# Two buffers instead of three for the high halves, each given back after its two matmul passes, and eight raw buffers instead of seven

## The chip, the cores and the metric

The kernel is one program that runs on all 8 NeuronCores of a Trainium2 chip. The metric is the device time in microseconds (us) of the slowest core; lower is better. No data goes from core to core: each core computes the output rows of its own 1,250 nodes and recomputes for itself what it needs of the others.

## What is computed

Two graph layers over 10,000 nodes with 128 features, each followed by a layer norm of the residual:

```python
def layer0(x, item, adj):            # adj is 10000 x 10000, fp32
    h = item @ W_item.T + b_item
    return relu(adj @ h + x @ W_user.T + b_user)

def layer1(x1, adj):
    msg = x1 @ W + B
    sens = exp(-(1.0 / adj - 1.0) ** 2 / 0.5)
    return where(adj < 1.0, sens, 0.0) @ msg

x1  = layernorm(x + layer0(x, item, adj))
out = layernorm(x1 + layer1(x1, adj))
```

The second layer of a core needs x1 of all nodes, so each core computes the whole first layer, `adj @ h` over all 10,000 x 10,000 entries (400 MB of fp32, read by every core), and the second layer for its own 1,250 rows alone.

## The kernel before

**Tiles and units.** The source nodes are cut into 79 tiles of 128 (some of 98 and 46 rows). The target nodes are cut into 8 blocks of 1,024 columns, a ninth of 558, and the core's own 1,250. The adjacency comes in 427 **units**, numbered by `x`. A **main unit** is two tiles of one block, 128 x 2048 fp32, 1 MB. An **own unit** is one tile of the core's own 1,250 columns, 128 x 1250, 0.6 MB. Within a block of 40 main units, an own unit comes after about every fifth main one, so that a usual round is one own and five main units. (In the ninth block main units are three tiles, 128 x 1674.)

**The way of a unit.** SyncE loads it into `raw[x % RAW]` (L522). ScalarE (ACT) copies it, rounded to fp32r, into `high[x % HALVES]` (L664). VectorE (DVE) writes `raw - high` over the raw buffer, as `low[x % RAW]` (L827). TensorE (PE) makes three passes, each of 4 matmuls of 512 columns for a main unit: L879 multiplies the high half by `feat_high`, L883 the high half by `feat_low`, L888 the low half by `feat_high`. The last matmul of the third pass counts up `multiplied`.

**Who waits for whom.** PE waits for `high_ready` ahead of its first pass and for `low_ready` ahead of its third. DVE waits for `high_ready`. With RAW = 7, SyncE issues the load of unit x when `multiplied` says that unit x-7 is done. With HALVES = 3, ACT writes the high half of unit x when unit x-3 is done with all its three passes (L663).

**The second layer in between.** From an own unit the second layer's weights are made: a mask on DVE (L822) in the loop step of the own unit, ahead of that unit's low half; then Ln (L657) two steps later, Exp (L653) three steps later, a square four steps later on ACT (L649) for every second tile or three steps later on DVE (L811) for the others, and a last Exp (L641 or L644) five steps later. In each loop step ACT does this work ahead of the step's high half, and DVE its own ahead of the step's low half. PE applies the weights in fp32 (L923, 6 instructions) after a later unit, usually the next own one.

**At the end of a block** ACT reads the sums out of PSUM (L612), which stands in its order behind the high half of the second unit after the block's last. DVE adds x (L740); PE transposes (L935), DVE takes the statistics (L749, L753, L757), ACT and DVE compute the reciprocal deviation (L616, L620, L764 to L770), PE makes the product with the message weights (L946) and DVE the messages (L779). All engines run in program order, by a plan worked out on the host (`place_stages`); between engines there are semaphores only.

Item features (`y<-item_t` and the like) come by the GpSimd queue in the first two blocks, and PE makes 79 tiles of features (L858) from them.

Of the kernel before, what the change touches and what calls it, by code (L numbers as in the profile page):

```python
# [9 lines left out]
WEIGHT_BUFFERS = 3  # L10
# [219 lines left out]
def two_graph_layers(nc, adj, x_t, item_t, w_item_t, w_user_t, w_msg, b_item, b_user, b_msg, out):  # L230
# [7 lines left out]
    TILES, TILE, BLOCKS, UNITS, CHUNKS = pl.TILES, pl.TILE, pl.BLOCKS, pl.UNITS, pl.CHUNKS  # L238
# [2 lines left out]
    OWN_TILES = len(pl.own_tiles)  # L241
    EPS = 1e-5
    TINY = 2.0 ** -60
    RAW, HALVES, WBUFS, MSGS, ITEMS = 7, 3, WEIGHT_BUFFERS, 16, 3
    SLOT = 2 * WIDE
    LAST = BLOCKS - 1

# [3 lines left out]
    with ctx:  # L251
        def sb(name, shape, dtype=F32):
            return ctx.enter_context(nc.sbuf_tensor(name, shape, dtype))
# [4 lines left out]
        def sem(name):  # L258
            return ctx.enter_context(nc.semaphore(name))
# [8 lines left out]
        feat_low = sb("feat_low", [P, TILES, D], F32R)  # L268
# [50 lines left out]
        def sums_own(layer, j):  # L319

            wide = pl.OWN_PARTS[j][1]
            if j < 2:
                return (first_own if layer == 1 else second_own)[j][:, 0:wide]
            return both_own[:, 0:wide] if layer == 1 else both_own[:, HALF:HALF + wide]
# [16 lines left out]
        raw_loaded = [sem(f"raw_loaded{i}") for i in range(RAW)]  # L341
        high_ready = sem("high_ready")
        low_ready = sem("low_ready")
        multiplied = sem("multiplied")
        applied = sem("applied")

        weights_loaded = {u: sem(f"weights_loaded{u}") for u, (kind, _, _) in enumerate(pl.uses) if kind == "reread"}
        weights_stored = [sem(f"weights_stored{i}") for i in range(WBUFS)]
        masked = sem("masked")
# [43 lines left out]
        def width(x):  # L393
            b = pl.units[x][0]
            return OWN if b is None else pl.WIDTH[b]

        def area(x):

            tiles = pl.units[x][1]
            return pl.PAD[tiles[0]], len(tiles) * width(x)  # L400

        def pieces(x):

            b = pl.units[x][0]
            if b is None:
                return [(sums_own(1, j), at, wide) for j, (at, wide, _) in enumerate(pl.OWN_PARTS)]
            return [(stream[j][:, 0:wide], at, wide) for _, j, at, wide, _ in pl.chunks[2 * b:2 * b + 2]]
# [6 lines left out]
        def wait_raw(eng, i):  # L414
            eng.wait_ge(raw_loaded[i % RAW], (i // RAW + 1) * 16)
# [36 lines left out]
        def message(t):  # L452
            return msg[0:TILE[t], made_at[t] % MSGS, :]
# [24 lines left out]
        def turned_bank(n):  # L478
            return stream[n % 2] if n >= CHUNKS - 2 else spare

        def product_bank(n):
            return first_own[0] if n == CHUNKS - 1 else spare

        def y_of(n):
            return y_last if pl.chunks[n][0] == LAST else y
# [98 lines left out]
        def _(act):  # L584
# [9 lines left out]
            for x in range(pl.LAST_X):  # L594
# [8 lines left out]
                for n in pl.stage("sums", x):  # L603
                    b, j, at, wide, _ = pl.chunks[n]
# [17 lines left out]
                for _ in pl.stage("own_sums", x):  # L622
# [4 lines left out]
                    for j in (2, 0, 1):  # L627
                        at, wide, _ = pl.OWN_PARTS[j]
# [30 lines left out]
                if x < UNITS:  # L659
                    rows, cols = area(x)  # L660
                    wait_raw(act, x)
                    if x >= HALVES:
                        act.wait_ge(multiplied, x - HALVES + 1)  # L663
                    nc.scalar.activation(high[x % HALVES][0:rows, 0:cols], raw[x % RAW][0:rows, 0:cols], ACT.Copy).then_inc(high_ready, 1)  # L664

            act.wait_ge(applied, TILES)
# [1 line left out]
            for j in (2, 0):  # L668
                at, wide, _ = pl.OWN_PARTS[j]
# [175 lines left out]
        def _(pe):  # L845
# [19 lines left out]
            for x in range(pl.LAST_X):  # L865
                if x < UNITS:
                    b, tiles = pl.units[x]
                    wide_all = width(x)
                    starts = x == (pl.first_own_unit if b is None else pl.block_start[b])
                    stops = x == (pl.last_own_unit if b is None else pl.block_end[b])  # L870
                    move_high, move_low = high[x % HALVES], low[x % RAW]
                    pe.wait_ge(high_ready, x + 1)
                    if x <= pl.block_end[0]:
                        pe.wait_ge(feat_low_ready, max(group_of[t] for t in tiles) + 1)
                    for i, t in enumerate(tiles):
                        for j, (acc, at, wide) in enumerate(pieces(x)):
                            if b is not None and b > 0 and starts and i == 0:
                                pe.wait_ge(sums_out, 2 * (b - 1) + j + 1)
                            nc.tensor.matmul(acc, feat_high[0:TILE[t], t, :], move_high[0:TILE[t], i * wide_all + at:i * wide_all + at + wide],  # L879
                                             start=starts and i == 0, stop=False, skip_group_check=b is None)  # L880
                    for i, t in enumerate(tiles):
                        for acc, at, wide in pieces(x):
                            nc.tensor.matmul(acc, feat_low[0:TILE[t], t, :], move_high[0:TILE[t], i * wide_all + at:i * wide_all + at + wide],  # L883
                                             start=False, stop=False, skip_group_check=b is None)
                    pe.wait_ge(low_ready, x + 1)
                    for i, t in enumerate(tiles):
                        for acc, at, wide in pieces(x):
                            last = nc.tensor.matmul(acc, feat_high[0:TILE[t], t, :], move_low[0:TILE[t], i * wide_all + at:i * wide_all + at + wide],  # L888
                                                    start=False, stop=stops and i == len(tiles) - 1, skip_group_check=b is None)
                    last.then_inc(multiplied, 1)  # L890
# [17 lines left out]
                for t in pl.stage("apply", x):  # L908
                    i = apply_of[t]
# [12 lines left out]
                    for j, (at, wide, _) in enumerate(pl.OWN_PARTS):  # L922
                        last = nc.tensor.matmul(sums_own(2, j), message(t), w[0:TILE[t], at:at + wide],  # L923
                                                start=i == 0 and j < 2, stop=i == TILES - 1, skip_group_check=True)
                    last.then_inc(applied, 1)

                for n in pl.stage("turn", x):
# [5 lines left out]
                    at = pl.chunks[n][2]  # L933
                    for i, _, here, rows in tiles_of(n):
                        last = nc.tensor.transpose(turned_bank(n)[0:rows, i * D:(i + 1) * D], y_of(n)[:, at + here:at + here + rows], ident[:])  # L935
                    last.then_inc(turned, 1)
                for n in pl.stage("product", x):
# [6 lines left out]
                    at = pl.chunks[n][2]  # L944
                    for i, _, here, rows in tiles_of(n):
                        last = nc.tensor.matmul(product_bank(n)[0:rows, i * D:(i + 1) * D], y_of(n)[:, at + here:at + here + rows], w_centred[:],  # L946
                                                start=True, stop=True)
                    last.then_inc(msg_product, 1)

                for _ in pl.stage("own_turn", x):  # L950
                    pe.wait_ge(own_y_ready, 1)
                    pe.wait_ge(msg_ready, CHUNKS - 2)
                    for j in range(3):
                        for p, i, _, at, rows in own_tiles_of(j):
                            last = nc.tensor.transpose(own_bank[j][0:rows, i * D:(i + 1) * D], y[:, at:at + rows], ident[:])
                    last.then_inc(n_turned, 1)
                for _ in pl.stage("own_product", x):
                    pe.wait_ge(own_x1_ready, 1)
                    for j in range(3):
                        for p, i, _, at, rows in own_tiles_of(j):  # L960
                            last = nc.tensor.matmul(own_bank[j][0:rows, i * D:(i + 1) * D], y[:, at:at + rows], w_centred[:],
                                                    start=True, stop=True)
                    last.then_inc(own_product, 1)
                for _ in pl.stage("own_in", x):
                    for j in range(3):
                        at = 0
                        for p, _, _, _, rows in own_tiles_of(j):
                            nc.tensor.matmul(sums_own(2, j)[:, at:at + rows], x1_own[0:rows, p, :], ident[0:rows, 0:rows],
                                             start=False, stop=False, skip_group_check=True)
# [3 lines left out]
            for j in (2, 0, 1):  # L973
                pe.wait_ge(z_copied[j], 1)
                for p, i, _, at, rows in own_tiles_of(j):
                    last = nc.tensor.transpose(out_bank[j][0:rows, i * D:(i + 1) * D], z_t[:, at:at + rows], ident[:])
# [39 lines left out]
```

## Time and profile before

| | |
|---|---|
| median of 3 runs | 1384.16 us (1381.18 to 1390.26) |
| the profiled execution's own time | 1378.6 us |
| its span, slowest core (core 4) | 1376.6 us |
| spans of the 8 cores | 1368.2 to 1376.6 us |
| mean granted TensorE clock | 0.989 to 0.993 |
| busy share of core 4: PE, DVE, ACT | 97%, 83%, 77% |
| DMA, mean over the span | 309 GB/s |

The span is the time from the first to the last instruction of a core. The blocks begin on PE at 14, 179, 330, 478, 623, 770, 915, 1062 and 1208 us of core 4's span. Matmuls overlap and their ends are modelled, so that the busy share of PE says little alone; the distance from start to start says at which rate it goes. In a timeline a row is one instruction or several merged: start, duration, engine, line, out<-in, count, and in brackets the idle time of the engine before it and what ended that.

### The profile page before, as it was taken

How to read it: one execution, taken by the hardware profiler on the slowest of the kernel's cores; microseconds unless marked ns; L12 is line 12 of the kernel's file. 1: busy time of each engine (PE TensorE's matmuls, PEld its weight loads, DVE VectorE, ACT ScalarE, POOL GpSimd, SP SyncE). 2: the span in 40 equal slices, each digit the busy share in tenths (PEclk: the TensorE clock that was granted, in tenths of full speed). 3: DMA queues.
4: the chain of work that ended last, by engine and by line, in shares of the span. 5: the costliest groups of instructions: out<-in, count | busy, mean ns of one | idle time of the engine just before them, and what ended most of it. 6: DMA issues, size and time to landing. Idle time of an engine off the chain costs nothing.

```text
span 1376.6 us, 14894 instructions; the slowest of 8 cores (1368.2 to 1376.6 us)
## 1 busy us (share of the span) xinstructions
PE 1328.8 (97%) x5920; PEld 1045.6 (76%) x5920; DVE 1148.6 (83%) x994; ACT 1066.0 (77%) x782; POOL 23.3 (2%) x49
## 2 busy tenths in 40 slices
PE   6899989999999999999999999999999999999996
PEld 5667777777877777777777777778777777788883
DVE  4778889888888899888988898889888988888974
ACT  3656777887878888888878888888788888889852
POOL 1000000000000000000000000000000000000000
PEclk9999999999999999999999999999999999999998
DMA  9999999999999999999989999999989999878840
GB/s 251 329 318 338 321 334 322 326 305 332 330 320 319 325 347 318 345 320 341 335 313 312 344 330 333 328 332 337 329 298 323 339 334 335 297 262 287 295 149 19
DMA packets 68869, 425.87 MB, mean 309 GB/s; under 512 B 7918, under 2 KB 9808, under 8 KB 28864
## 3 DMA queue, kind: packets, MB, share of 16 engines
q1 hardware_dynamic: 63440, 406.07, 87.5%
q0 software_dynamic: 4784, 18.66, 4.4%
q8 instruction: 47, 0.77, 0.2%
q10 hardware_dynamic: 576, 0.20, 0.2%
q14 instruction: 22, 0.18, 0.0%
HBM read 421.05 MB, written 3.84 MB: 309 GB/s over the span
## 4 chain that ended last, share of the span: by engine, by line
PE 84%; DMA 8%; DVE 4%; ACT 2%; issue 1%; SPq 0%; DVEq 0%; ACTq 0%
PE stream L879 20%; PE stream L888 20%; PE stream L883 20%; PE second_own L923 10%; DMA raw<-adj 8%; PE first_own L888 3%; PE first_own L879 3%; PE first_own L883 2%; PE both_own L923 2%; DVE low L827 2%; ACT high L664 1%; PE spare L946 1%; PE stream L902 1%; PE both_own L888 1%; PE both_own L883 1%
## 5 line engine op out<-in xcount | busy, mean ns | idle before, releaser
L827 DVE TENSOR_TENSOR low<-raw,high 128x2048 fp32r<-128x2048 f32 (+2 forms) x427 | 884.2, 2082 | 186.3 <-ACT high L664 185.2
L664 ACT ACTIVATE high<-raw 128x2048 fp32r<-128x2048 f32 (+2 forms) x427 | 742.8, 1744 | 248.7 <-PE stream L888 168.7
L879 PE MATMUL stream<-high,feat_high 128*128 128x512 f32 (+4 forms) x1422 | 390.0, 397 | 19.5 <-ACT high L664 12.3
L888 PE MATMUL stream<-low,feat_high 128*128 128x512 f32 (+4 forms) x1422 | 371.0, 384 | 6.5 <-DVE low L827 6.4
L883 PE MATMUL stream<-high,feat_low 128*128 128x512 f32 (+4 forms) x1422 | 369.2, 382 | 0.0
L879 PEld LDWEIGHTS stream<-high,feat_high 128*128 128x128 f32 (+2 forms) x1422 | 257.0, 190 | 75.3 <-ACT high L664 21.0
L888 PEld LDWEIGHTS stream<-low,feat_high 128*128 128x128 f32 (+2 forms) x1422 | 259.5, 189 | 65.7 <-DVE low L827 16.2
L883 PEld LDWEIGHTS stream<-high,feat_low 128*128 128x128 f32 (+2 forms) x1422 | 261.8, 189 | 52.2
L923 PE MATMUL second_own<-weights,msg 128*128 128x512 f32 x256 | 120.8, 594 | 0.0
L822 DVE SCALAR_TENSOR_TENSOR weights<-raw 128x1250 f32<-128x1250 f32 x66 | 95.9, 1453 | 0.0
L657 ACT ACTIVATE weights<-weights 128x1250 f32<-128x1250 f32 x69 | 85.2, 1235 | 2.3 <-DVE weights L822 2.1
L653 ACT ACTIVATE weights<-weights 128x1250 f32<-128x1250 f32 x69 | 85.1, 1233 | 0.0
L923 PEld LDWEIGHTS second_own<-weights,msg 128*128 128x128 f32 x256 | 45.4, 189 | 34.0 <-issue 30.8
L888 PE MATMUL first_own<-low,feat_high 128*128 128x512 f32 (+2 forms) x158 | 50.5, 401 | 5.5 <-DVE low L827 5.4
L811 DVE SCALAR_TENSOR_TENSOR weights<-weights 128x1250 f32<-128x1250 f32 x36 | 52.3, 1453 | 0.9 <-ACT weights L653 0.9
L879 PE MATMUL first_own<-high,feat_high 128*128 128x512 f32 (+2 forms) x158 | 52.9, 416 | 0.0
L883 PE MATMUL first_own<-high,feat_low 128*128 128x512 f32 (+2 forms) x158 | 50.0, 398 | 0.0
L923 PEld LDWEIGHTS both_own<-weights,msg 128*128 128x128 f32 x128 | 24.3, 190 | 30.6 <-issue 30.6
L644 ACT ACTIVATE weights<-weights 128x1250 f32<-128x1250 f32 x36 | 44.5, 1236 | 0.9 <-DVE weights L811 0.9
L641 ACT ACTIVATE weights<-weights 128x1250 f32<-128x1250 f32 x33 | 40.7, 1234 | 0.0
L649 ACT ACTIVATE weights<-weights 128x1250 f32<-128x1250 f32 x33 | 40.7, 1232 | 0.0
L923 PE MATMUL both_own<-weights,msg 128*128 128x226 f32 x128 | 34.9, 354 | 0.0
(134 smaller groups left out, 626.5 us busy)
## 6 DMA issues: line engine op xcount, KB each, us to landing
raw<-adj SPq DMA_DIRECT2D x312, 1024.0 KB, 9.4
raw<-adj SPq DMA_DIRECT2D x78, 625.0 KB, 8.5
raw<-adj SPq DMA_DIRECT2D x25, 837.0 KB, 6.9
x_blk<-x_t POOLq DMA_DIRECT2D x8, 512.0 KB, 10.6
over<-adj POOLq DMA_DIRECT2D x6, 625.0 KB, 11.1
early_weights<-weights POOLq DMA_DIRECT2D x5, 625.0 KB, 10.7
raw<-early_weights SPq DMA_DIRECT2D x5, 625.0 KB, 3.9
y<-item_t POOLq DMA_DIRECT2D x10, 256.0 KB, 8.9
```

The costliest lines, as they stand in the source:

```text
L641: nc.scalar.activation(w, w, ACT.Exp, scale=-2.0).then_inc(weighted, 1)
L644: nc.scalar.activation(w, w, ACT.Exp, bias=-2.0, scale=-2.0).then_inc(weighted, 1)
L653: nc.scalar.activation(w, w, ACT.Exp, scale=-1.0).then_inc(inverted, 1)
L657: nc.scalar.activation(w, w, ACT.Ln, bias=TINY).then_inc(logged, 1)
L664: nc.scalar.activation(high[x % HALVES][0:rows, 0:cols], raw[x % RAW][0:rows, 0:cols], ACT.Copy).then_inc(high_ready, 1)
L811: nc.vector.scalar_tensor_tensor(w, w, 2.0, w, ALU.subtract, ALU.mult).then_inc(dve_squared, 1)
L822: nc.vector.scalar_tensor_tensor(w, r, 1.0, r, ALU.is_lt, ALU.mult).then_inc(masked, 1)
L827: nc.vector.tensor_tensor(low[x % RAW][0:rows, 0:cols], raw[x % RAW][0:rows, 0:cols], f32(high[x % HALVES][0:rows, 0:cols]), ALU.subtract) ...
L879: nc.tensor.matmul(acc, feat_high[0:TILE[t], t, :], move_high[0:TILE[t], i * wide_all + at:i * wide_all + at + wide], start=starts and i = ...
L883: nc.tensor.matmul(acc, feat_low[0:TILE[t], t, :], move_high[0:TILE[t], i * wide_all + at:i * wide_all + at + wide], start=False, stop=Fal ...
L888: last = nc.tensor.matmul(acc, feat_high[0:TILE[t], t, :], move_low[0:TILE[t], i * wide_all + at:i * wide_all + at + wide], start=False, s ...
L923: last = nc.tensor.matmul(sums_own(2, j), message(t), w[0:TILE[t], at:at + wide], start=i == 0 and j < 2, stop=i == TILES - 1, skip_group_ ...
```

## The change

`HALVES` goes from 3 to 2 and `RAW` from 7 to 8; a high half and a raw buffer are both 8 KB in each partition, so the memory is the same. A new semaphore `high_used` is counted up by the last matmul of the second pass. ACT waits, ahead of the high half of unit x, for `high_used` and `low_ready` of unit x-2 (before: for `multiplied` of unit x-3). SyncE's wait at L520 takes RAW and thus goes from unit x-7 to x-8.

```diff
-    RAW, HALVES, WBUFS, MSGS, ITEMS = 7, 3, WEIGHT_BUFFERS, 16, 3
+    RAW, HALVES, WBUFS, MSGS, ITEMS = 8, 2, WEIGHT_BUFFERS, 16, 3
...
+        high_used = sem("high_used")
...
                     if x >= HALVES:
-                        act.wait_ge(multiplied, x - HALVES + 1)
+                        act.wait_ge(high_used, x - HALVES + 1)
+                        act.wait_ge(low_ready, x - HALVES + 1)
                     nc.scalar.activation(high[x % HALVES][0:rows, 0:cols], raw[x % RAW][0:rows, 0:cols], ACT.Copy).then_inc(high_ready, 1)
...
                         for acc, at, wide in pieces(x):
-                            nc.tensor.matmul(acc, feat_low[0:TILE[t], t, :], move_high[...],
-                                             start=False, stop=False, skip_group_check=b is None)
+                            last = nc.tensor.matmul(acc, feat_low[0:TILE[t], t, :], move_high[...],
+                                                    start=False, stop=False, skip_group_check=b is None)
+                    last.then_inc(high_used, 1)
                     pe.wait_ge(low_ready, x + 1)
```

## Rows read from the trace of the kernel before

**Rows 1.** The page: span, busy time of each engine, DMA rate in 40 slices.
```profile
span 1376.6 us, 14894 instructions; the slowest of 8 cores (1368.2 to 1376.6 us)
...
PE 1328.8 (97%) x5920; PEld 1045.6 (76%) x5920; DVE 1148.6 (83%) x994; ACT 1066.0 (77%) x782; POOL 23.3 (2%) x49
...
GB/s 251 329 318 338 321 334 322 326 305 332 330 320 319 325 347 318 345 320 341 335 313 312 344 330 333 328 332 337 329 298 323 339 334 335 297 262 287 295 149 19
```

**Rows 2.** Busy time by stage: length, PE, PEld, DVE, ACT, POOL, clock, DMA share, GB/s.
```profile
50.00:150.00 100.00, 93.01 (x429) 70.39 (x428) 81.64 (x61) 66.82 (x50) 6.45 (x12) 1.00 1.00 327
...
250.00:1208.00 958.00, 956.35 (x4151) 752.52 (x4149) 827.37 (x625) 784.94 (x555) 4.77 (x9) 1.00 0.96 326
1208.00:1377.00 169.00, 153.05 (x799) 123.59 (x799) 130.36 (x212) 119.58 (x112) 5.76 (x11) 0.94 0.60 200
```

**Rows 3.** Line L664: ACT's idle time until a load, 14 to 250 us.
```profile
  DMA raw<-adj: 63.8, 42
```

**Rows 4.** Line L664: ACT's idle time until PE, 250 to 1208 us.
```profile
  PE stream L888: 152.9, 132
```

**Rows 5.** Line L522, 14 to 180 us: from issue to landing of a load.
```profile
DMA to landing us min/median/max: 11.4/18.0/25.9
```

**Rows 6.** Timeline of PE in one round of block 4.
```profile
699.87 1.08 PE L883 MATMUL stream<-high,feat_low 128*128 128x512 f32 x4
...
701.71 1.07 PE L879 MATMUL stream<-high,feat_high 128*128 128x512 f32 x4
...
704.43 1.07 PE L879 MATMUL stream<-high,feat_high 128*128 128x512 f32 x4
...
713.72 0.63 PE L888 MATMUL first_own<-low,feat_high 128*128 128x512 f32 x2
```

**Rows 7.** Timeline of ACT in the same round.
```profile
697.43 1.23 ACT L653 ACTIVATE weights<-weights 128x1250 f32<-128x1250 f32 x1
698.56 1.90 ACT L664 ACTIVATE high<-raw 128x2048 fp32r<-128x2048 f32 x1
700.37 1.23 ACT L649 ACTIVATE weights<-weights 128x1250 f32<-128x1250 f32 x1
...
704.92 1.90 ACT L664 ACTIVATE high<-raw 128x2048 fp32r<-128x2048 f32 x1
```

**Rows 8.** Timeline of DVE in the same round.
```profile
706.86 2.29 DVE L827 TENSOR_TENSOR low<-raw,high 128x2048 fp32r<-128x2048 f32 x1 [0.65 <-ACT high L664]
709.07 1.45 DVE L822 SCALAR_TENSOR_TENSOR weights<-raw 128x1250 f32<-128x1250 f32 x1
710.44 1.45 DVE L827 TENSOR_TENSOR low<-raw,high 128x1250 fp32r<-128x1250 f32 x1
```

**Rows 9.** Timelines of ACT, DVE and PE after the end of block 4.
```profile
763.33 1.92 ACT L664 ACTIVATE high<-raw 128x2048 fp32r<-128x2048 f32 x1 [1.47 <-PE stream L888]
766.06 1.27 ACT L612 ACTIVATE y<-stream,b_user_col 128x512 f32<-128x512 f32 x2 [0.81 <-PE stream L888]
...
782.70 1.45 DVE L827 TENSOR_TENSOR low<-raw,high 128x1250 fp32r<-128x1250 f32 x1
...
763.99 1.10 PE L883 MATMUL stream<-high,feat_low 128*128 128x512 f32 x4
...
784.96 0.63 PE L888 MATMUL first_own<-low,feat_high 128*128 128x512 f32 x2
```

**Rows 10.** Timelines of ACT and PE in block 2, where messages are made.
```profile
347.31 1.92 ACT L664 ACTIVATE high<-raw 128x2048 fp32r<-128x2048 f32 x1 [2.25 <-PE stream L888]
...
345.67 0.62 PE L883 MATMUL stream<-high,feat_low 128*128 128x512 f32 x2
...
364.53 0.72 PE L888 MATMUL first_own<-low,feat_high 128*128 128x512 f32 x2
```

**Rows 11.** Timeline of PE in block 1, a wait and the unit behind it.
```profile
226.62 0.73 PE L888 MATMUL first_own<-low,feat_high 128*128 128x512 f32 x2 [1.83 <-DVE low L827]
...
228.57 2.05 PE L879 MATMUL stream<-high,feat_high 128*128 128x512 f32 x4
```

More of the change, by code:

```diff
@@ L882, in _ @@
                         for acc, at, wide in pieces(x):
-                            nc.tensor.matmul(acc, feat_low[0:TILE[t], t, :], move_high[0:TILE[t], i * wide_all + at:i * wide_all + at + wide],
-                                             start=False, stop=False, skip_group_check=b is None)
+                            last = nc.tensor.matmul(acc, feat_low[0:TILE[t], t, :], move_high[0:TILE[t], i * wide_all + at:i * wide_all + at + wide],
+                                                    start=False, stop=False, skip_group_check=b is None)
+                    last.then_inc(high_used, 1)
                     pe.wait_ge(low_ready, x + 1)
```

## The prediction, made before the changed kernel was run

> **What bounds the kernel now.** I read the page first. PE is busy for 1328.8 of 1376.6 us, and the DMA moves 300 to 347 GB/s in nearly all slices up to the 34th [rows 1], so either could be the bound, and where each rules decides what this change can do. The busy time by stage tells them apart. From 50 to 150 us the DMA engines are busy all the time at 327 GB/s, and PE shows 7 us of idle time in 100; from 250 to 1208 us PE is idle for under 2 us in 958, with the DMA engines at 0.96 [rows 2]. The idle time ahead of L664 says the same: up to 250 us ACT waits 63.8 us for loads [rows 3], later it waits 152.9 us, in 132 places, for PE's third pass of an earlier unit, which is the wait that the change rewrites [rows 4].
>
> Next, whether PE's busy time is full. Two main units start 2.72 us apart (701.71, 704.43), which is twelve matmuls at 0.227 us, and that distance stands wherever nothing waits [rows 6]. So from 250 to 1208 us PE is at its rate, and ACT's 152.9 us cost nothing, because ACT is ahead. The question is how far ahead it has to be, and how far the new waits let it be.
>
> **The eighth raw buffer.** It lets a load be issued one unit earlier. While loads rule, they land a median of 18.0 us after their issue [rows 5], six units' worth of PE time, with the DMA engines already full [rows 2]; another load in the queue adds no bandwidth. After 250 us loads are hidden. Its gain is bounded below by nothing and above by the DMA time that is not full up to 250 us. The stage row shows a share of 1.00 [rows 2], and a share rounded to that leaves about 1 us. I take 0. The extra count on L883 and the extra wait word on ACT cost nothing that the rows show: ACT's instructions follow one another without a gap although those of L664 already carry two waits [rows 7].
>
> **The high halves: the new earliest start.** Before, ACT may write the high half of unit x when unit x-3 is done, that is 0.1 us after PE's third pass over x-3 ends. Now it may when the second pass over x-2 ends. Between the two lie two of three passes, 2 x 0.91 = 1.82 us. For a plain run of main units this is harmless: the high half needs 1.9 us on ACT and the low half 2.3 us on DVE, and the wait falls away again once PE has fallen back. What costs is a round in which other work of ACT and DVE stands between. I follow one round, with PE's own times left as they are.
>
> PE's second pass over the second unit ahead of the marked high half ends at 699.87 + 1.08 = 700.95 [rows 6], so the high half that began at 698.56 [rows 7] begins at 701.05. Behind it ACT is bound by itself: a high half is followed by a weight step after 1.81 us (698.56 to 700.37), a weight step by a high half after 1.13 us (697.43 to 698.56) [rows 7]. Square at 702.86, high at 703.99, Exp at 705.80, high at 706.93 (before: 704.92, so 2.0 us later), ending at 708.84. DVE follows with low at 708.87, the mask 2.21 us later at 711.08 (706.86 to 709.07 in the row), the own low half 1.37 us later at 712.45 (709.07 to 710.44) [rows 8], which ends at 713.90. PE's third pass over the own unit began at 713.72 [rows 6] and now can't before 713.95: **0.23 us lost**. For the other half of the own units, whose square is on DVE, the chain starts one unit later (gate 703.78, Exp 705.59, high 706.72, own low ending 713.69): 0.02 us lost. So a round that had 1.8 us in hand has none left, and the whole change sits on the edge.
>
> **The sum.** I took, for each unit from 250 to 1208 us, how long its low half was ready ahead of PE's third pass. Where that was under 1.95 us, I moved the chain as above.
> - Usual rounds with 1.76 to 1.91 us in hand: 22 places, at 0.02 to 0.23 us, mean 0.12: 2.6 us.
> - The last own unit of blocks 2, 5 and 6, with 1.46 to 1.49 us in hand: 0.5 us each, 1.5 us.
> - Block ends. The PSUM reads (L612) stand behind a high half that now starts at 763.99 + 1.10 + 0.10 = 765.19 instead of 763.33, so the reads start at 767.01 instead of 766.06, 0.95 us late. The chain of ACT behind them stays 0.95 us late for four units, and the own low half of 782.70 ends at 785.10, against PE's 784.96 [rows 9]: 0.19 us with the signal. Six such ends: 1.1 us. At the end of block 1 no own unit stands between the blocks, PE waits for the reads, and the whole 0.95 us is lost.
> - Block 2 at 346 us: the high half there starts at 345.67 + 0.62 + 0.10 = 346.39, the next one, behind a Ln, 1.81 + 1.13 us later at 349.33 instead of 347.31. All that follows is 2.0 us late (four high halves, four ACT steps, then messages, mask and the own low half on DVE), and PE's 364.53 had 0.05 us in hand [rows 10]: 2.0 us.
> - Single places in blocks 5 and 7: 0.5 us. The tail, where PE has the fp32 matmuls of L923 behind nearly every unit and mostly more than 2 us in hand: 1 us.
>
> Together 2.6 + 1.5 + 1.1 + 0.95 + 2.0 + 0.5 + 1 = 9.7 us. Up to 250 us nothing: there a load ends later than the new gate opens. The profiled execution took 1378.6 us (span 1376.6 and 2.0 around it), 5.6 under the median of 1384.2. I forecast 1378.6 + 9.7 = 1388 for a profile like it and **1394 us** for the median.
>
> **The bounds of the unknown.** I haven't seen ACT start on the new waits. If a step of ACT or DVE follows the one before at its full duration (1.90 and 1.23 instead of 1.81 and 1.13; 2.29 and 1.45 instead of 2.21 and 1.37) [rows 7, 8], the two kinds of round lose 0.23 + 0.6 and 0.02 + 0.4 us, on the mean 0.63; with the 8 own units of each of blocks 2 to 7, 48 rounds, this is 30 us and, with the rest of the sum, 37. From the other side: if PE's lags hand the next place its slack, or if the ends of matmuls, which are modelled, come 0.1 us earlier, the usual rounds cost nothing and 5 us remain; with the odd places hidden too, 0. I take the back-to-back distances since they are measured in this very chain.
>
> **Rivals.**
> 1. *The slack suffices everywhere*: 0 to 4 us. For it: the margins are used up by only 0.02 to 0.23 us. Against: the place in block 2 has 0.05 us in hand and moves by 2.0. Time 1386.
> 2. *The round becomes bound by ACT and DVE*: the full-duration bound, or new waits cost ACT a start of their own (0.1 us in three links of 48 rounds is 14 us). The other terms of the sum are 7 us, so from 0.15 us in each of the 48 rounds on (in the place of 0.12 in 22 of them) it passes 14 us: there it decides for slower. Between 16 and 37 us: 1400 to 1421, say 1408.
> 3. *Faster: the eighth raw buffer tells.* Up to 250 us ACT waits 63.8 us for loads [rows 3], and PE with it in part. Should a deeper queue raise the rate from 327 GB/s [rows 2] to the best slice's 347 [rows 1], 6% of 236 us is 14 us, less the sum above: 1380. It takes 24 us gained there to end faster by over 1%, more than that; I see no mechanism for so much with the DMA engines already at 1.00.
> 4. *The clock falls.* After PE waited 1.83 us for a low half at 226.62, the next unit's first pass took 2.05 instead of 1.07 us [rows 11], the lower of the two levels (1.2 GHz); such a dip costs some 1.5 us. If each new wait in 48 rounds did that: 72 us, 1466. Against: from 50 to 150 us PE waits 7 us in many pieces, and the granted clock is 1.00 [rows 2]. One or two dips, at the 2.0 us place above all, are inside my range. The Trainium skill, "TensorE: Matmul & The Clock Gate", section "A second HAM failure mode: psum-queue depth-cycling", says that frequent short idles between groups of matmuls can make the gate swing between its two levels. By that rule this rival would be the likely one; the trace disagrees for waits of this size.
>
> **Chances.** 5 to 16 us slower, as forecast: 0.45. Rival 1: 0.25. Rival 2: 0.22. Rival 3: 0.06. Rival 4: 0.02. A measurement of this kernel can tell about 1%, 14 us. Slower by over 1% (above 1398): rivals 2 and 4 and the upper end of the forecast, 0.28. Faster by over 1%: most of rival 3's upper part, 0.04. Within 1%: 0.68. The range leaves out rival 4, the upper half of rival 2 and most of rival 3: 1381 to 1411 us.
>
> **What would show it.** In the changed profile: (a) L664 waits for PE L883 in the place of L888, in more than 132 places; (b) from 250 to 1208 us the blocks begin later, the ninth near 1217 instead of 1208 us, with waits of PE for low halves (L888 after DVE L827) of 0.1 to 0.3 us ahead of own units; (c) the high half of a usual round starts about 1.8 us later against PE, and PE's start distance of 2.72 us stays; (d) the start of block 1 stays at 179 us within 2; (e) the granted clock stays 1.00 from 250 to 1208 us. I am wrong if block starts don't move (rival 1), if each own unit waits 0.5 us or more (rival 2), if block 1 begins several us earlier (rival 3), or if the clock row falls (rival 4).

## The result, and the profile of the changed kernel

The changed kernel takes 1399.5 us (median of 4 runs, 1397.3 to 1402.8) against 1385.1 us of before on the same chip: the ratio is 1.0114, with a 95% interval of 1.0087 to 1.0140. So the change costs 1.1%: 15.8 us by that ratio, 14.4 between the two medians. The forecast was 9.7.

In some executions, of the kernel before too, the four cores of one die show a lower granted clock (in this profile cores 0 to 3, mean 0.970; in that of run 6 below cores 4 to 7), so I read single cores of the other die, here core 4 (span 1397.6 us, clock 0.990; before 1376.6 and 0.991), and take run 6's block lengths from its cores 0 to 3.

The first view is busy time by stage on core 4, columns as in [rows 2]:

```profile
50.00:150.00 100.00, 89.35 (x415) 67.87 (x414) 77.98 (x59) 62.89 (x47) 5.90 (x11) 1.00 0.99 319
250.00:1224.00 974.00, 969.07 (x4165) 754.72 (x4164) 831.35 (x626) 793.45 (x558) 4.77 (x9) 1.00 0.99 323
1224.00:1398.00 174.00, 154.31 (x799) 123.23 (x799) 132.91 (x213) 120.20 (x113) 5.76 (x11) 0.94 0.61 190
```

PE's idle time in the long middle stage went from 1.6 us [rows 2] to 4.9, while the stage grew by more, and the tail (1208 to 1377 us before) grew from 169 to 174 us. Little of the loss is shown as idle time: a matmul that starts 0.24 us late is covered by the modelled end of the one before it. The starts tell more. This table has the length of each block on PE, from the first matmul of a block to that of the next, as the median of the 8 cores:

| kernel | block 1 begins | block 1 | 2 | 3 | 4 | 5 | 6 | 7 | tail |
|---|---|---|---|---|---|---|---|---|---|
| before | 178.1 | 149.4 | 147.2 | 145.0 | 146.8 | 145.0 | 147.2 | 146.4 | 167.6 |
| changed | 181.8 | 153.7 | 151.8 | 145.7 | 147.7 | 146.6 | 148.1 | 148.0 | 172.7 |

Blocks 3 to 7 lose 0.7 to 1.6 us each, 5.7 together, blocks 1 and 2 over 4 each, the tail 5.1, and block 1 begins 3.7 us later.

The second view is the idle time ahead of L666 (L664 before) on core 4, from 250 to 1224 us:

```profile
  PE stream L885: 135.2, 128
  issue: 30.8, 44
  PE both_own L885: 9.1, 9
```

The releaser is now the second pass (L885) where it was the third [rows 4]. The waits put down to PE are no more than before (128 + 9, against 132 for `stream` and 10 for `both_own`); new are the 44 for which the profile names no releaser. One of them, at 712.63 below, begins 0.09 us after a second pass has ended, so it is the gate's.

Then the round that the prediction followed, its timelines of ACT, DVE and PE, for comparison with [rows 6 to 8]:

```profile
712.63 1.92 ACT L666 ACTIVATE high<-raw 128x2048 fp32r<-128x2048 f32 x1 [0.57 <-issue]
714.45 1.23 ACT L650 ACTIVATE weights<-weights 128x1250 f32<-128x1250 f32 x1
715.59 1.90 ACT L666 ACTIVATE high<-raw 128x2048 fp32r<-128x2048 f32 x1
717.39 1.24 ACT L642 ACTIVATE weights<-weights 128x1250 f32<-128x1250 f32 x1
718.52 1.90 ACT L666 ACTIVATE high<-raw 128x2048 fp32r<-128x2048 f32 x1
...
720.46 2.29 DVE L829 TENSOR_TENSOR low<-raw,high 128x2048 fp32r<-128x2048 f32 x1 [0.65 <-ACT high L666]
722.67 1.45 DVE L824 SCALAR_TENSOR_TENSOR weights<-raw 128x1250 f32<-128x1250 f32 x1
724.04 3.73 DVE L829 TENSOR_TENSOR low<-raw,high 128x1250 fp32r<-128x1250 f32 x2
...
711.46 1.08 PE L885 MATMUL stream<-high,feat_low 128*128 128x512 f32 x4
...
724.18 0.62 PE L881 MATMUL first_own<-high,feat_high 128*128 128x512 f32 x2
...
725.55 0.73 PE L891 MATMUL first_own<-low,feat_high 128*128 128x512 f32 x2
```

Read it as a chain (the **gate** is the earliest moment at which ACT may write a high half). The second pass ends at 711.46 + 1.08 = 712.54, and 0.09 us later the high half starts, at 712.63. From there to the start of the own low half (724.04) it is 11.41 us; the prediction had 712.45 - 701.05 = 11.40. The third pass over the own unit would have come 1.13 us after 724.18, at 725.31, and comes at 725.55: 0.24 us lost, where 0.23 were forecast.

And PE in the tail, at two of the places that lost most, first the changed kernel, then before (the same units):

```profile
1243.16 1.10 PE L891 MATMUL stream<-low,feat_high 128*128 128x384 f32 x6
...
1248.68 1.01 PE L891 MATMUL first_own<-low,feat_high 128*128 128x512 f32 x2 [3.25 <-DVE low L829]
...
1322.83 1.10 PE L891 MATMUL stream<-low,feat_high 128*128 128x384 f32 x6 [2.78 <-DVE low L829]
```

```profile
1226.53 1.03 PE L888 MATMUL stream<-low,feat_high 128*128 128x384 f32 x6
...
1230.66 0.84 PE L888 MATMUL first_own<-low,feat_high 128*128 128x512 f32 x2 [1.93 <-DVE low L827]
...
1302.12 1.34 PE L888 MATMUL stream<-low,feat_high 128*128 128x384 f32 x6 [1.95 <-DVE low L827]
```

PE waited for these low halves already before. There was no slack to use up, so what comes later in the chain of ACT and DVE falls on PE: the waits go from 1.93 to 3.25 us and from 1.95 to 2.78. All eight cores show the same within 0.05 us.

### The profile page after: what moved, and what is told of

It is laid out like the page before. It is cut to its first block and busy times, and to the rows that moved or that the text cites. A ratio compares the mean times of both kernels' runs of the same rounds, so it can differ in the third digit from the quotient of the medians.

```text
span 1400.8 us, 14895 instructions; the slowest of 8 cores (1394.2 to 1400.8 us)
## 1 busy us (share of the span) xinstructions
PE 1352.2 (97%) x5920; PEld 1063.1 (76%) x5920; DVE 1150.9 (82%) x994; ACT 1071.1 (76%) x782; POOL 23.4 (2%) x49
## 5 line engine op out<-in xcount | busy, mean ns | idle before, releaser
L666 ACT ACTIVATE high<-raw 128x2048 fp32r<-128x2048 f32 (+2 forms) x427 | 746.1, 1748 | 282.5 <-PE stream L885 182.9
L881 PE MATMUL stream<-high,feat_high 128*128 128x512 f32 (+4 forms) x1422 | 395.1, 401 | 19.0 <-ACT high L666 12.6
L891 PE MATMUL stream<-low,feat_high 128*128 128x512 f32 (+4 forms) x1422 | 379.2, 390 | 6.7 <-DVE low L829 6.3
L885 PE MATMUL stream<-high,feat_low 128*128 128x512 f32 (+4 forms) x1422 | 376.4, 388 | 0.0
L881 PEld LDWEIGHTS stream<-high,feat_high 128*128 128x128 f32 (+2 forms) x1422 | 262.1, 193 | 74.3 <-ACT high L666 22.0
L891 PEld LDWEIGHTS stream<-low,feat_high 128*128 128x128 f32 (+2 forms) x1422 | 264.8, 193 | 68.9 <-DVE low L829 19.4
L885 PEld LDWEIGHTS stream<-high,feat_low 128*128 128x128 f32 (+2 forms) x1422 | 267.7, 193 | 52.5
L885 PE MATMUL first_own<-high,feat_low 128*128 128x512 f32 (+2 forms) x158 | 50.7, 402 | 0.0
L891 PEld LDWEIGHTS first_own<-low,feat_high 128*128 128x128 f32 (+2 forms) x158 | 24.2, 193 | 14.3 <-DVE low L829 11.6
```

Of the source, the lines that this page charges most:

```text
L885: last = nc.tensor.matmul(acc, feat_low[0:TILE[t], t, :], move_high[0:TILE[t], i * wide_all + at:i * wide_all + at + wide], start=False, s ...
```

## The experiments

All ratios are to the kernel before on the same chip, with 95% intervals; before took 1378.5 us there for experiments 1 to 4, 1379.6 us for experiments 5 to 8. The table has all of them, blocks again as medians of the cores, from one profile of each kernel:

| kernel | time, us | ratio (95%) | block 1 begins | 1 | 2 | 3 | 4 | 5 | 6 | 7 | tail |
|---|---|---|---|---|---|---|---|---|---|---|---|
| changed, again | 1395.8 | 1.0119 (1.0105-1.0133) | 179.1 | 152.3 | 150.2 | 145.7 | 147.7 | 146.5 | 148.1 | 148.0 | 172.7 |
| 2 halves, 7 raw | 1393.7 | 1.0112 (1.0099-1.0125) | 177.6 | 152.7 | 150.2 | 145.7 | 147.7 | 146.5 | 148.1 | 148.0 | 172.8 |
| 3 halves, 7 raw, early | 1376.5 | 0.9985 (0.9977-0.9994) | 177.6 | 149.6 | 147.0 | 145.0 | 146.8 | 145.0 | 147.2 | 146.4 | 166.0 |
| 3 halves, 6 raw, late | 1381.6 | 1.0022 (1.0013-1.0030) | 177.2 | 149.9 | 147.2 | 145.0 | 146.8 | 145.0 | 147.2 | 148.1 | 166.4 |
| 4 halves, 6 raw, early | 1380.4 | 1.0005 (0.9996-1.0014) | 178.3 | 150.3 | 147.0 | 145.4 | 146.8 | 145.2 | 147.2 | 148.3 | 165.1 |
| 2 halves, 8 raw, late | 1452.3 | 1.0537 (1.0524-1.0551) | 178.2 | 160.9 | 158.4 | 153.1 | 154.2 | 153.0 | 155.4 | 157.1 | 176.3 |
| 2 halves, 3 in the tail, 7 raw | 1389.4 | 1.0069 (1.0056-1.0083) | 179.5 | 152.3 | 150.2 | 145.7 | 147.7 | 146.5 | 148.1 | 147.8 | 166.1 |
| changed, half a square | 1393.9 | 1.0107 (1.0091-1.0122) | 180.3 | 152.6 | 149.8 | 145.7 | 147.3 | 145.8 | 148.1 | 148.3 | 171.2 |

"Early" is a high half given back after two passes, "late" one given back after three.

**1. The change without its eighth raw buffer.**

```diff
-    RAW, HALVES, WBUFS, MSGS, ITEMS = 8, 2, WEIGHT_BUFFERS, 16, 3
+    RAW, HALVES, WBUFS, MSGS, ITEMS = 7, 2, WEIGHT_BUFFERS, 16, 3
```

> Two high halves with the new waits, but seven raw buffers as before: the change without its eighth buffer. The profile of the changed kernel lost 3 to 5 us before block 1 begins, some 11 us from there to the ninth block, and 5 us in the tail. Theory G (all of it comes from the later gate of the high halves): no part of it depends on the raw buffers, so the blocks 1 to 8 last as in the changed kernel within 1 us each, the tail too, and the time is that of the changed kernel within 3 us: 1396 to 1402. Theory R (the eighth load in flight slows the loads of the first block): block 1 begins about 4 us earlier than in the changed kernel, near 178 us, the rest is as in the changed kernel, and the time is 1395.

The ratio is that of the change (1.0112 against 1.0114). Blocks 3 to 7 and the tail are equal to the changed kernel's within 0.1 us. So all of the loss from block 3 on belongs to the high halves. Block 1, however, began at 177.6 us, which is what theory R had foretold, and block 2 was 1.6 us shorter; that called for run 5.

**2. The early giving back alone, with three high halves.**

```diff
-    RAW, HALVES, WBUFS, MSGS, ITEMS = 8, 2, WEIGHT_BUFFERS, 16, 3
+    RAW, HALVES, WBUFS, MSGS, ITEMS = 7, 3, WEIGHT_BUFFERS, 16, 3
```

> Three high halves and seven raw buffers as before, with the new waits (a high half is given back after two passes): the early giving back alone. Theory G: the gate opens 1.82 us earlier than before, so every place that had slack has more of it, and only places that had none can gain: the wait at 365 us in block 2 (0.1 us) and a few in the tail, 0 to 3 us in all. Time 1382 to 1386 where before is 1385. Rival (ACT's extra wait or PE's extra count has a price of its own, 0.05 to 0.1 us for each of 427 units where ACT or PE is the bound): 5 us or more slower than before, seen as a start distance of main units over 2.72 us.

Block 1 is 0.2 us longer and no other block is, so the extra wait and the extra count cost nothing that can be seen, and the tail is 1.6 us shorter. The time is 0.15% below before, and the interval leaves 1 out. This is the version that beats both kernels, by little.

**3. Two high halves, given back late.**

```diff
-                        act.wait_ge(high_used, x - HALVES + 1)
-                        act.wait_ge(low_ready, x - HALVES + 1)
+                        act.wait_ge(multiplied, x - HALVES + 1)
```

> The changed kernel, but a high half is given back after all three passes, as before: the gate opens another 0.91 us later. Theory G: a usual round, which in the changed kernel has 0.0 us in hand ahead of the third pass over the own unit, now loses the whole 0.91 us, and a place that has 0.5 us in hand loses 0.4. Of the 48 rounds in blocks 2 to 7 two in each block have fp32 matmuls of 1.94 us ahead of the own unit and lose nothing: 36 x 0.9 = 33 us, with block 1, block ends and the tail some 42 us over the changed kernel: 1435 to 1450. If the slack of a round is in truth larger than 0.9 us (the losses of the changed kernel come from something else): within 10 us of the changed kernel.

It took 1452.3 us, 5.4% over before and some 58 us over the same with the early giving back; I had expected 42. PE's timeline in the usual round of block 4 (core 6) shows why:

```profile
736.62 1.07 PE L880 MATMUL stream<-high,feat_high 128*128 128x512 f32 x4
...
739.50 1.09 PE L880 MATMUL stream<-high,feat_high 128*128 128x512 f32 x4
...
742.42 1.08 PE L880 MATMUL stream<-high,feat_high 128*128 128x512 f32 x4
...
745.36 0.62 PE L880 MATMUL first_own<-high,feat_high 128*128 128x512 f32 x2
...
747.07 0.74 PE L890 MATMUL first_own<-low,feat_high 128*128 128x512 f32 x2 [0.41 <-DVE low L828]
```

Three starts in a row are no longer 2.72 us apart but 2.88, 2.92 and 2.94, which is ACT's own distance of a weight step and a high half (1.81 + 1.13 = 2.94 [rows 7]), and the own unit waits on top. I had charged the own unit only. The direction and the order of size (0.91 us of gate for 6.5 to 9.1 us in each of blocks 1 to 7) speak for the gate; the sum was made too simply.

**4. Six raw buffers instead of seven, nothing else.**

```diff
-    RAW, HALVES, WBUFS, MSGS, ITEMS = 7, 3, WEIGHT_BUFFERS, 16, 3
+    RAW, HALVES, WBUFS, MSGS, ITEMS = 6, 3, WEIGHT_BUFFERS, 16, 3
```

> The kernel before with six raw buffers instead of seven. From 250 us on, a load has to land, be split and multiplied within the time of six units, 17 us and more; landing took 9.4 us at the median, so nothing waits for loads: blocks 2 to 7 last as before. In block 0, where the DMA engines are busy all the time with seven, they stay so with six (loads there land 18 us after their issue because they queue, and a shorter queue only shortens that): block 1 begins within 2 us of before, and the time is 1385 to 1388. Theory R (more loads in flight make the first block slower) would have block 1 begin 2 to 4 us earlier than before, 1381. If the number of raw buffers does hold the loads up, block 1 begins 3 us later or more.

Block 1 begins at 177.2 us, within 1 us of seven buffers. The whole price of a raw buffer is 0.22%. By block it isn't shown where: block 7 is 1.7 us longer, but the tail is 1.2 us shorter. Raw buffers are not what the kernel lacks.

**5. The changed kernel once more.** No edit.

> The changed kernel itself once more, on the same chip as the next three. With seven raw buffers instead of eight the ratio to before was 1.0112, and block 1 began at 177.6 us (median of the cores) instead of 181.8. If the eighth raw buffer costs nothing (the late block 1 was of that one run): block 1 begins at 176 to 179 us again, the ratio is 1.010 to 1.013. Theory R (the eighth load in flight slows block 0): block 1 begins at 181 us or later, in this run too, and the ratio is 1.013 or more.

The ratio is 1.0119, and block 1 begins at 179.1 us, at the edge of the stretch that I had given and 2.7 us before that of the first profile. Block 2 has 150.2 us, as with seven raw buffers. So neither the start at 181.8 us nor the long block 2 of the first profile comes with every run. Theory R as I wrote it (181 us or later, 1.013 or more) isn't borne out, and with eight raw buffers and with seven the intervals overlap. A smaller price isn't excluded: over all profiles block 1 begins at 177.6 to 179.5 us with seven (four profiles) and at 178.2 to 181.8 with eight (four profiles). A difference of up to about 0.2% in time stays open, one way or the other.

**6. Two high halves, but three in the tail.**

```diff
+        half_of, last_in, before_in = {}, {}, {}
+        for x in range(UNITS):
+            half_of[x] = x % (2 if x < pl.block_start[LAST] else 3)
+            before_in[x] = last_in.get(half_of[x])
+            last_in[half_of[x]] = x
...
-                    if x >= HALVES:
-                        act.wait_ge(high_used, x - HALVES + 1)
-                        act.wait_ge(low_ready, x - HALVES + 1)
+                    if before_in[x] is not None:
+                        act.wait_ge(high_used, before_in[x] + 1)
+                        act.wait_ge(low_ready, before_in[x] + 1)
```

(`high[x % HALVES]` becomes `high[half_of[x]]` in its three places; HALVES is 3, RAW 7.)

> Seven raw buffers, the new waits, two high halves up to the end of block 7 and three from the ninth block on. Theory G (the tail's 5 us come from the high halves' gate, too): blocks 1 to 7 as with two halves and seven raw buffers (152.7, 150.2, 145.7, 147.7, 146.5, 148.1, 148.0), the tail 166 to 167.6 instead of 172.8, the ratio to before 1.0112 less 5.5/1378 = 1.007. Rival (the tail is late for another reason, the state in which it is entered, or a fall of the clock that goes with the run): the tail stays at 171 to 173 and the ratio at 1.011.

Blocks 1 to 7 keep the loss, and the tail has 166.1 us instead of 172.8. The ratio falls to 1.0069. PE's wait at the place shown above is now (core 0):

```profile
1241.52 0.73 PE L897 MATMUL first_own<-low,feat_high 128*128 128x512 f32 x2 [1.06 <-DVE low L835]
```

1.06 us, where it was 3.25 with two halves and 1.93 with three given back late; the three halves given back early of run 2 have the same 1.06. At the other place PE waits 1.96 us again. The tail's 5 us are the gate's, too.

**7. One link of the chain made shorter.** The square that ACT makes for every second tile is made over 625 of its 1250 columns, so that the kernel leaves out the square of the other 625; it is the changed kernel otherwise.

```diff
                         act.wait_ge(inverted, u + 1)
+                        w = w[:, 0:OWN // 2]
                         nc.scalar.activation(w, w, ACT.Square, bias=-1.0).then_inc(act_squared, 1)
```

> The changed kernel, in which the square that ACT makes of every second tile's weights is made over 625 of the 1250 columns only (the others keep the value before the square, so that part of the second layer's weights is not computed). The instruction takes some 0.5 us less. If the round is bound by the chain of ACT from the gate over the square and the last Exp to the low half of the own unit, the third pass over the own unit waits no more where it waited 0.24 us (one own unit in block 3, one in block 4, one in block 5, one in block 1) and behind block ends (0.15 us): blocks 3, 4 and 5 get 0.2 to 0.6 us shorter, blocks 1 to 7 together 2 to 3 us, the tail up to 1. Places whose chain has no square on ACT (0.9 us twice in block 2, 0.5 in block 5) stay. If the bound were ACT's or DVE's total work or PE, nothing of this would stay local: either all rounds gain 0.5 us or none.

ACT and then PE in the same round of block 4 (core 4):

```profile
709.12 0.71 ACT L651 ACTIVATE weights<-weights 128x625 f32<-128x625 f32 x1
710.03 1.92 ACT L667 ACTIVATE high<-raw 128x2048 fp32r<-128x2048 f32 x1 [0.20 <-issue]
...
718.85 0.61 PE L882 MATMUL first_own<-high,feat_high 128*128 128x512 f32 x2
...
720.00 0.73 PE L892 MATMUL first_own<-low,feat_high 128*128 128x512 f32 x2
```

The square takes 0.71 us, the next high half waits 0.20 us (so the gate, not ACT, sets its start now), and the third pass over the own unit comes 1.15 us after the first, where it came 1.37 (724.18 to 725.55) in the changed kernel. Against the rerun of the changed kernel on core 4, PE's third pass comes 0.21 or 0.22 us earlier at the three own units with 0.24 us (blocks 3, 4, 5), and 0.15 us earlier behind the ends of blocks 3 and 4 and at the last own units of blocks 2, 5 and 6. The 0.5 us place in block 5, which has no square in its chain, keeps 0.39 of its 0.49 us. That is the pattern of a local chain, not of a total. Blocks 4 and 5 are 0.4 and 0.7 us shorter, the tail 1.5; the sum over blocks 1 to 7 is 0.9 us (1038.5 to 1037.6), less than the 2 to 3 that I wrote. Blocks 3, 6 and 7 lose at a unit near their beginning 0.19, 0.24 and 0.22 us that they didn't lose in the rerun: PE comes there earlier and waits anew. Block 1 is 0.3 us longer, for which no cause was looked for. The two ratios (1.0107 and 1.0119) overlap, so that this run speaks by its places and not by its time.

**8. The opposite trade: four high halves, six raw buffers.**

```diff
-    RAW, HALVES, WBUFS, MSGS, ITEMS = 8, 2, WEIGHT_BUFFERS, 16, 3
+    RAW, HALVES, WBUFS, MSGS, ITEMS = 6, 4, WEIGHT_BUFFERS, 16, 3
```

> The opposite trade: four high halves, given back after two passes, and six raw buffers. Three halves with the new waits took 0.9985 of before, and six raw buffers with three halves 1.0022. The gate opens so early that no place waits for it; what is left is the price of the seventh raw buffer. Blocks 1 to 6 as before (149.5, 147.0, 145.0, 146.8, 145.0, 147.2), the tail 166, block 7 148 as with six buffers: ratio 0.998 to 1.002. If the time before was still held up by the high halves, faster than 0.998.

No difference to before can be told. The tail gets its shortest time (165.1 us), and blocks 1 and 7 give it back (150.3 and 148.3). Blocks 2 to 6 are no shorter than with three halves given back early.

## Why the prediction came out as it did

The forecast of a loss that starts from the gate of the high halves held. The time (1399.5) lies in the range, but the size was too small by a third or more: 9.7 us forecast, 14.4 to 15.8 measured, which is the upper end of the 5 to 16 us given. "Slower by over 1%", which came, had a chance of 0.28 only. By its steps:

- **Bound.** PE at its rate from 250 us on, loads before. Right: main units still come 2.72 us apart in the changed kernel (713.30, 716.02 in core 4's timeline), and against seven, with the same high halves, neither six nor eight raw buffers move blocks 2 to 6.
- **Eighth raw buffer, 0.** Within what was measured (1.0112 with seven, 1.0114 and 1.0119 with eight). The first profile's block 1, 3.7 us late, missed sign (d), that it stays within 2 us; the rerun has it at 179.1. A price of 1 or 2 us isn't excluded (run 5).
- **Usual rounds.** Forecast 0.23 and 0.02 us; the third pass comes 0.24 us late at the three own units with the square on ACT, and 0.02 to 0.10 at 16 other places. Run 7 shows the chain by taking 0.5 us from one link. But the start behind each of these waits comes some 0.1 us later still (see the last section), a term that the prediction put at nothing: together these 19 places lose 4.0 us, against 2.6 forecast.
- **Last own units of blocks 2, 5 and 6.** Forecast 0.5 us each, measured 0.15, with that 0.1 us 0.25. Over-sized: I moved them by the full shift of a usual round.
- **Block ends.** The read of the sums starts at 779.17, on the heels of the high half of 777.35, as worked out. Forecast 0.19 us at six ends; the third pass comes 0.15 late at the two of blocks 3 and 4, and less than 0.1 us is lost elsewhere. End of block 1: forecast 0.95, measured 0.91 us (two halves, seven raw, core 6).
- **Block 2 at 346 us.** Forecast 2.0 us, at the own unit. Measured 2.0, in other places: 0.20 and 0.89 at two units ahead of it, 0.88 at the own unit.
- **The gate's shift, 1.82 us everywhere.** That holds where PE's passes follow one another. Where PE has the fp32 matmuls of L923 between the two points (1.95 us in the round of [rows 6], 714.28 to 716.23), the gate moves by most of their time too. In block 2 of the kernel before (core 4) a high half began at 440.39 us that the new waits would let begin at 443.40, 3.0 us later. So this place and one like it in block 6, with 2.8 us in hand, lost 0.34 and 0.41 us, though the prediction had looked only at places with under 1.95. Two others, with 2.2 and 2.8 us in hand, lost 0.35 and 0.25; their chains weren't followed.
- **Single places in blocks 5 and 7.** Forecast 0.5 us together, measured 0.58 and 0.42.
- **Together, 250 us to the ninth block**: forecast 8.7 us, measured 10.0 (core 6, two halves and seven raw buffers against before, where that core had a wait of 0.85 us that it has no more). That they are so near is in part luck: 32 places where PE now waits for a low half are 5.9 us late together, and the 0.1 us behind each, which is in no term, makes 3.5 of the rest.
- **Up to 250 us, nothing.** Wrong by some 1.5 us: two units of block 1, near 200 us, where loads had just caught up with PE, lose 0.6 and 0.95 us, of which a part comes back when loads rule again.
- **The tail, 1 us: the step that failed.** It lost 5.1 us (167.6 to 172.7 us). The prediction said that the fp32 matmuls leave PE "mostly more than 2 us in hand". Mostly isn't always: at two places PE had already waited for DVE for 1.93 and 1.95 us before, with nothing in hand, and lost 1.3 and 0.8 us; two units in a row between them had 2.2 and 1.15 us, and lost 0.7 and 0.9. And the same fp32 matmuls move the gate later: the unit ahead of these two had 3.5 us in hand and was left with 0.2. Run 6 takes these 5 us back, and 1.6 more that the early giving back is worth in the tail by itself (run 2), and leaves blocks 1 to 7 as they were.
- **Rivals.** The full-duration bound (rival 2) is out: the distances in the chain are the overlapped ones, 1.82, 1.14, 1.80 and 1.13 us, though the rival's 14 us were reached by another road. Faster (rival 3) found nothing. The clock (rival 4) shows 1.00 by stage from 250 us on, but one place is lost to it, on some cores. At the end of block 1 PE waits for the reads of the sums; core 4 before, and then in the first profile of the changed kernel:

```profile
330.47 1.45 PE L879 MATMUL stream<-high,feat_high 128*128 128x512 f32 x4 [0.87 <-ACT y L612]
```

```profile
336.61 1.73 PE L881 MATMUL stream<-high,feat_high 128*128 128x512 f32 x4 [1.78 <-ACT y L613]
338.14 1.91 PE L885 MATMUL stream<-high,feat_low 128*128 128x512 f32 x4
```

After the wait of 1.78 us a pass takes 1.91 instead of 1.08 us, at the lower level of 1.2 GHz, and the unit takes some 1.5 us longer. Seven of the eight cores have this dip in the first profile, one in the rerun, and 15 of 40 over the five kernels where the wait is 1.78 us. None of the 32 cores has it where the wait is 0.87 us (before, runs 2, 4 and 8), and all eight have it where it is 2.73 us (run 3). So it makes up the 1.6 us by which block 2 was longer in the first profile, and it is a price of the change that is paid on some cores and not on others; the forecast had left it to its range. The rounds' waits of 0.02 to 0.3 us brought no dip. The Trainium skill, "TensorE: Matmul & The Clock Gate", section "A second HAM failure mode: psum-queue depth-cycling", has frequent short idles between groups of matmuls make the gate swing; for waits of this size this is not borne out here.

## What to carry to other kernels

A buffer between engines is worth the time by which it lets the writer run ahead, not its count: follow the writer's chain from the moment the buffer is free to the reader's need, with the other work of each engine in between, at the measured start-to-start distances. Freeing a buffer at its true last use cost nothing that could be seen here and gave 0.15%, but using that gain to drop a buffer moved the gate 1.8 us later, and more where the reader has other work in between, and spent slack that a 97% busy engine needed. And look first for the places that already wait: they have no slack at all and take the whole delay, as this kernel's tail did.

## What the runs showed that I had not expected

- A short wait of PE costs more than its length. The pair of matmuls behind the wait takes 0.73 us where it takes 0.63 [rows 6] without one. The starts of the next unit say the same: at 31 of the 32 places where PE newly waits for a low half between 250 us and the ninth block (core 6, two halves and seven raw buffers), it comes 0.09 to 0.14 us later than the late third pass alone accounts for, whether that is 0.02 or 0.9 us late.
- With two halves given back late, PE takes on ACT's distance (2.94 us) for three units in a row of a round, so a loss at one place turned into a loss over a stretch within 0.91 us of gate.
- Loads hardly care how many raw buffers there are: block 1 begins at 177.2 and 178.3 us with six, at 177.6 to 179.5 with seven and at 178.2 to 181.8 with eight. More buffers never made it earlier.
